# An attention prologue rebuilt: norms per tile over 128 partitions, query and key products first, first shifts sent straight to their rows

### Which function is being tuned?

```python
xn = layernorm(x)                                   # x: 1 x 2048 x 128, float32
q, k, v = split(xn @ W_attn.T + b_attn)             # 16 heads of 8
att = softmax(where(causal, q @ k.T / sqrt(8), -inf))
attention = (att @ v) @ W_proj.T + b_proj
probs = softmax(xn @ choice_w.T)                    # 8 experts
G, I = top_k(probs.T, 512)
h = silu(xn[I] @ w1)                                # 128 -> 256
ffn = scatter_add(G * (h @ w2))                     # 256 -> 128
out = x + attention + ffn
```

### What does the change do?

- Loads: the first chunk of x, then the weights, then the other chunks. The weights' transposes are copied out by ScalarE, not VectorE.
- Products: queries and keys of a chunk first, value products later, in banks of their own; the router's logits are spread between them.
- Norms: a product per tile of 128 tokens places 8 tiles of 16 heads on 128 partitions, so one reduction takes the maxima of all tiles. They are transposed into a row of one partition, where a running maximum over the tiles is made in four steps; two small products turn it back into a column, which is the scale of the square root. The flag comes from the same row, and the all-reduce on GpSimd is gone.
- Splitting: part and remainder are made from the product's bank, per chunk, in three pieces (chunk 0, chunk 1, chunks 2 and 3).
- Shifts: those of the first group and chunk go by 16 transfers of one row each straight into `q_aug`; the others go to DRAM by two transfers. The constant rows of `q_aug` and `k_aug` are filled by transfers, and the memset of the whole `k_aug` on GpSimd is gone.

In the diff new code is kept, and most of the code that it replaces, which stands above, is cut.

```diff
-    PIECES = [(0, N), (N, T)]
+    PIECES = [(0, N), (N, 2 * N), (2 * N, T)]
...
+        most = sb("most", [P, 2, 2])
...
+        NB = P // H
+        head_sel = sb("head_sel", [P, 2 * P - H], BF16)
+        bound = sb("bound", [P, 2, P])
+        shift = sb("shift", [P, 2, P], BF16)
...
-        N_PIECE_DMAS = [2 * 3 + 2, 2 * 2 * 3 + 1]
+        N_PIECE_DMAS = 2 * 3
...
-            for c in range(NC):
+            def load_x(c):
                 sp.dma_start(x_sb[:, TPC * c:TPC * (c + 1), :], x_t[:, TPC * c:TPC * (c + 1), :])\
                   .then_inc(s_x[c], 16)
+            load_x(0)
             sp.dma_start(w_rows[:, 0:3, :], w_attn.rearrange("(i p) c -> p i c", p=P)).then_inc(s_w, 16)
             sp.dma_start(w_rows[:, 3, :], w_proj).then_inc(s_w, 16)
             sp.dma_start(cw_rows[:, :], choice_w).then_inc(s_w, 16)
+            for c in range(1, NC):
+                load_x(c)
             with nc.allow_non_contiguous_dma("a bias per partition"):
                 sp.dma_start(b_qk[:, :], b_attn[0:2 * C].rearrange("(i p) -> p i", p=P)).then_inc(s_bias, 16)
             sp.dma_start(b_v[:, :], b_attn[2 * C:3 * C].partition_broadcast(P)).then_inc(s_bias, 16)
             sp.dma_start(b_o[:, :], b_proj.partition_broadcast(P)).then_inc(s_bias, 16)
-            sp.wait_ge(s_const, 1)
...
+            sp.wait_ge(s_const, 2)
+            sp.dma_start(shift_rows[:, 1:NSH, :].rearrange("h i (c t) -> h (i c) t", t=N),
+                         zeros[:, :].unsqueeze(1).broadcast_to([H, (NSH - 1) * NC, N])).then_inc(s_shiftsent, 16)
+            for a in range(2):
+                sp.dma_start(q_aug[HALF * a + ROWS + 1:HALF * a + KR, :, chunk(0)],
+                             zeros[0:NSH - 1, :].unsqueeze(1).broadcast_to([NSH - 1, HG // 2, N]))\
+                  .then_inc(s_stage_q[0], 16)
+                sp.dma_start(k_aug[SHIFTS[a], :, :].rearrange("r p (m t) -> r (p m) t", t=P),
+                             ones_pp[0:NSH, :].unsqueeze(1).broadcast_to([NSH, HG // 2 * NT, P]))\
+                  .then_inc(s_ones, 16)
+            def store_part(i, side, part):
                 rows = [r for r, p in enumerate((K_PART, Q_PART)[side]) if p == part]
                 step = rows[1] - rows[0] if len(rows) > 1 else 1
-                a, b = cols or PIECES[i]
-                sp.wait_ge(s_cast[side][i], part + 1)
+                a, b = PIECES[i]
+                for c in range(a // N if part < 2 else b // N - 1, b // N):
+                    sp.wait_ge(s_cast[side][c], part + 1)
                 sp.dma_start(part_rows[side, :, rows[0]:rows[-1] + 1:step, a:b],
                              parts[:, side, part, a:b].unsqueeze(1).broadcast_to([P, len(rows), b - a]))\
-                  .then_inc(done, 16)
-            def store_parts(i, some, done, cols=None):
-                for part in some:
+                  .then_inc(s_dram[i], 16)
+            def store_parts(i):
+                for part in range(3):
                     for side in range(2):
-                        store_part(i, side, part, done, cols)
-            store_parts(0, range(3), s_dram[0])
+                        store_part(i, side, part)
+            store_parts(0)
...
+            store_parts(1)
+            sp.wait_ge(s_dram[0], 16 * N_PIECE_DMAS)
             stage_products(sp, 0, chunk(0), s_stage_q[0])
             stage_k(sp, 0, chunk(0), s_stage_k[0])
-            store_shifts(1, s_dram[1])
+            sp.wait_ge(s_shift, 1)
+            for h in range(HG):
+                for n in range(TPC):
+                    sp.dma_start(q_aug[HALF * (h % 2) + ROWS:HALF * (h % 2) + ROWS + 1, h // 2, P * n:P * (n + 1)],
+                                 shift[H * n + h:H * n + h + 1, 0, :]).then_inc(s_stage_q[0], 16)
+            for i in range(2):
+                sp.dma_start(shift_rows[:, 0, i * T // 2:(i + 1) * T // 2].rearrange("h (m t) -> m h t", t=P),
+                             shift[:, i, :]).then_inc(s_shiftsent, 16)
+            store_parts(2)
+            sp.wait_ge(s_shiftsent, 16 * (1 + 2))
             sp.wait_ge(s_flag, 1)
             loose = sp.value_load(flag[0:1, 0:1], min_val=0, max_val=1)
...
-            store_parts(1, range(3), s_dram[1], (N, 2 * N))
-            sp.wait_ge(s_dram[1], 16 * (N_PIECE_DMAS[1] - 6))
+            sp.wait_ge(s_dram[1], 16 * N_PIECE_DMAS)
             stage_q(sp, 0, chunk(1), s_stage_q[1])
             stage_k(sp, 0, chunk(1), s_stage_k[1])
-            store_parts(1, range(3), s_dram[1], (2 * N, T))
-            sp.wait_ge(s_dram[1], 16 * N_PIECE_DMAS[1])
+            sp.wait_ge(s_dram[2], 16 * N_PIECE_DMAS)
             for c in range(2, NC):
                 stage_q(sp, 0, chunk(c), s_stage_q[c])
                 stage_k(sp, 0, chunk(c), s_stage_k[c])
...
-            pool.memset(kk_tile[:, :, :], 0.0).then_inc(s_const, 1)
-            pool.memset(ones_pp[:, :], 1.0).then_inc(s_const, 1)
+            step(pool.affine_select(out=head_sel[:, :], in_=head_sel[:, :], compare_op=ALU.is_ge, fill=0.0,
+                                    base=D * (P - H), pattern=[[-D, 2 * P - H]], channel_multiplier=1))
+            pool.affine_select(out=head_sel[:, :], in_=head_sel[:, :], compare_op=ALU.is_ge, fill=0.0,
+                               base=D - 1 - D * (P - H), pattern=[[D, 2 * P - H]], channel_multiplier=-1)\
+                .then_inc(s_const, 1)
             pool.memset(v_grp[:, 0, :, :, D:], 1.0).then_inc(s_const, 1)
-            pool.memset(k_aug[:, :, :], 1.0).then_inc(s_const, 1)
...
+            pool.wait_ge(s_xn, NC)
...
+            pool.memset(sel_sum[:, :, :, :, :], 0.0).then_inc(s_const, 1)
+            for i in range(NP):
+                pool.wait_ge(s_dram[i], 16 * N_PIECE_DMAS)
...
+            def square(c, side):
+                act.activation(sq[:, side, chunk(c)], flat(3 * (c % 2) + 1 - side), ACT.Square,
+                               bias=b_qk[:, 1 - side:2 - side]).then_inc(s_sq, 1)
+            def first_part(c, side):
+                act.activation(parts[:, side, 0, chunk(c)], flat(3 * (c % 2) + 1 - side), ACT.Identity,
+                               bias=b_qk[:, 1 - side:2 - side]).then_inc(s_cast[side][c], 1)
+            def squares_and_parts(c):
+                act.wait_ge(s_qkv_ps, c + 1)
+                for side in range(2):
+                    square(c, side)
+                    first_part(c, side)
+            def second_parts(side):
+                for c in range(2, NC):
+                    act.wait_ge(s_rem[side][c], 1)
+                    act.activation(parts[:, side, 1, chunk(c)], (kT, qT)[side][:, chunk(c)], ACT.Copy)\
+                       .then_inc(s_cast[side][c], 1)
             deviation(0)
+            act.wait_ge(s_wt_ps, 1)
+            act.activation(wT[:, :, :], flat(0).rearrange("p (i c) -> p i c", i=4), ACT.Copy).then_inc(s_wt, 1)
+            act.activation(cwT[:, :], flat(1)[:, 0:E], ACT.Copy).then_inc(s_wt, 1)
             deviation(1)
             copy_xnT(0)
             deviation(2)
+            copy_xnT(1)
             deviation(3)
...
+            act.wait_ge(s_bias, 48)
+            squares_and_parts(0)
+            copy_xnT(2)
+            copy_xnT(3)
+            squares_and_parts(1)
+            squares_and_parts(2)
+            act.wait_ge(s_qkv_ps, NC)
+            square(NC - 1, 0)
+            square(NC - 1, 1)
+            first_part(NC - 1, 0)
+            first_part(NC - 1, 1)
+            act.wait_ge(s_norm, 2 * NC)
+            act.wait_ge(s_keycol, 1)
+            for i in range(2):
+                act.activation(bound[:, i, :], flat(7)[:, (2 + i) * P:(3 + i) * P], ACT.Sqrt,
+                               scale=key_col[:, i:i + 1]).then_inc(s_mb, 1)
             act.wait_ge(s_ident, 1)
             act.activation(unread[:, :], ident[:, 0:1], ACT.Exp)
-            for side in range(2):
-                cast(side, 1, 1)
+            second_parts(0)
+            second_parts(1)
             act.sem_inc(s_exp, SB)
             act.sem_inc(s_pfree, PB)
             act.wait_ge(s_lmax, 1)
             act.activation(r_p[:, :, :], r_p[:, :, :], ACT.Exp).then_inc(s_lexp, 1)
-            act.wait_ge(s_shift, 2)
...
+            def remainder(c, side):
+                dve.wait_ge(s_cast[side][c], 1)
+                dve.scalar_tensor_tensor(out=(kT, qT)[side][:, chunk(c)], in0=flat(3 * (c % 2) + 1 - side),
+                                         scalar=b_qk[:, 1 - side:2 - side], in1=parts[:, side, 0, chunk(c)],
+                                         op0=ALU.add, op1=ALU.subtract).then_inc(s_rem[side][c], 1)
+            def second_part(c, side):
+                dve.wait_ge(s_rem[side][c], 1)
+                dve.tensor_copy(parts[:, side, 1, chunk(c)], (kT, qT)[side][:, chunk(c)])\
+                   .then_inc(s_cast[side][c], 1)
+            def third_part(side, a, b):
+                for c in range(a // N, b // N):
+                    dve.wait_ge(s_cast[side][c], 2)
```

(260 more changed lines are left out.)

44 lines of the change are left out of this document (8 added, 36 removed).

### What does the profiler show before the change?

The page is one execution under the profiler, slowest core; times in us unless marked ns, Lnnn a source line. Parts: engine busy times, 40 slices in busy tenths (PEclk is TensorE's granted clock), DMA queues, the critical chain, the costliest instruction groups (busy, mean ns, idle before and its releaser), DMA issues.

```text
span 353.7 us, 6205 instructions
## 1 busy us (share of the span) xinstructions
PE 307.8 (87%) x2430; PEld 105.9 (30%) x2430; DVE 187.6 (53%) x406; ACT 289.1 (82%) x328; POOL 123.2 (35%) x122
## 2 busy tenths in 40 slices
PE   1885759888899899986999799999999999999982
PEld 0542712212112332321232242423233242423262
DVE  5939965777957969540317334152236343443054
ACT  1197858889999999995999679898999989899920
POOL 8410200760000000058838548384836006241500
PEclk9999558899999999996999989999999999999999
DMA  6026269498111301014325414143424304050319
GB/s 179 0 92 206 58 204 374 132 209 104 55 34 36 100 30 56 2 60 124 98 79 96 124 20 87 38 63 107 59 74 97 75 30 65 1 95 0 32 44 257
DMA packets 35745, 31.78 MB, mean 90 GB/s; under 512 B 3704, under 2 KB 30544, under 8 KB 35712
## 3 DMA queue, kind: packets, MB, share of 16 engines
q1 hardware_dynamic: 27248, 24.00, 21.5%
q0 software_dynamic: 8464, 7.35, 13.7%
HBM read 14.36 MB, written 16.97 MB: 89 GB/s over the span
## 4 chain that ended last, share of the span: by engine, by line
PE 52%; DVE 16%; ACT 14%; issue 7%; DMA 5%; POOL 2%; SPq 2%; ACTq 0%; DVEq 0%
PE bank L1234 26%; PE bank L1216 13%; ACT probs L743 11%; PE bank L1290 5%; DVE probs L1057 3%; PE bank L1283 3%; PE bank L1276 1%; DMA xn<-total_dram 1%; POOL parts L627 1%; DVE passed L942 1%; DVE above L954 1%; DMA x_sb<-in_L_attn_x_dram 1%; PE bank L1142 1%; DVE y_acc L1078 1%; DMA product_dram<-parts 1%
## 5 line engine op out<-in xcount | busy, mean ns | idle before, releaser
L743 ACT ACTIVATE probs<-bank 128x1024 f32<-128x1024 f32 x272 | 256.0, 1053 | 26.3 <-PE bank L1216 21.3
L1234 PE MATMUL bank<-probs,v_grp 128*32 128x512 f32 (+3 forms) x1280 | 150.7, 553 | 9.9 <-DVE probs L1057 8.3
L1216 PE MATMUL bank<-q_aug,k_aug 51*128 51x512 bf16 (+3 forms) x640 | 89.8, 360 | 3.9 <-ACT probs L743 2.0
L652 POOL DMA_INDIRECT total_dram<-m_space,token x32 | 51.9, 1620 | 73.6 <-DVE m_space L1043 66.3
L1057 DVE TENSOR_TENSOR probs<-probs,causal 128x512 f32<-128x512 f32 (+1 forms) x80 | 45.6, 592 | 41.8 <-ACT probs L743 41.6
L627 POOL DMA_INDIRECT parts<-xn_dram,token x32 | 33.0, 1030 | 86.0 <-DVE gate L1024 76.5
L1216 PEld LDWEIGHTS bank<-q_aug,k_aug 51*128 51x128 bf16 x640 | 22.1, 95 | 118.9 <-ACT probs L743 85.1
L1234 PEld LDWEIGHTS bank<-probs,v_grp 128*32 128x32 f32 x1280 | 27.3, 109 | 61.3 <-issue 34.7
L1033 DVE COPY m_space<-bank 128x512 f32<-128x512 f32 x16 | 11.0, 690 | 27.7 <-PE bank L1283 27.7
L1043 DVE TENSOR_TENSOR m_space<-bank,gate 128x512 f32<-128x512 f32 x8 | 5.5, 690 | 32.0 <-PE bank L1290 32.0
L1290 PE MATMUL bank<-w_x,hT 128*128 128x128 f32 x128 | 19.2, 295 | 2.9 <-DVE hT L1036 2.9
(11 more groups left out here) (133 smaller groups left out, 216.8 us busy)
## 6 DMA issues: line engine op xcount, KB each, us to landing
y_dram<-y_acc SPq DMA_DIRECT2D x16, 256.0 KB
q_aug<-product_dram SPq DMA_DIRECT2D x32, 96.0 KB
k_aug<-product_dram SPq DMA_DIRECT2D x32, 96.0 KB, 2.2
w_x<-in_L_ffn_w_dram POOLq DMA_DIRECT2D x16, 128.0 KB
product_dram<-parts SPq DMA_DIRECT2D x4, 384.0 KB, 3.1
product_dram<-parts SPq DMA_DIRECT2D x6, 256.0 KB, 3.2
product_dram<-parts SPq DMA_DIRECT2D x2, 768.0 KB, 5.1
x_sb<-in_L_attn_x_dram SPq DMA_DIRECT2D x4, 256.0 KB, 4.1
```

The source lines that it names most:

```text
L652: pool.indirect_dma_start(total_dram, bass.IndirectOffsetOnAxis(ap=token[:, e, t:t + 1], axis=0), y_exp[:, e % 2, t, :], None, compute_op= ...
L743: act.activation(dst, src, ACT.Exp, scale=SCALE).then_inc(s_exp, 1)
L1216: last = pe.matmul(scores[(NU * g + u) % SB][:, a, at:at + width], k_aug[HEAD_ROWS[a], p, j * P:(j + 1) * P], q_aug[HEAD_ROWS[a], p, c * N ...
L1234: last = pe.matmul(acc[32 * h:32 * h + 32, first:first + width], v_grp[:, g % 2, j, h, :], probs[:, (NS * g + k) % PB, h, at:at + width], ...
```

### How long did it take before?

| What | Before |
|---|---|
| median of 3 runs | 355.49 us |
| profiled execution, its own time | 355.48 us |
| span of its profile | 353.7 us |
| TensorE matmul busy | 307.8 us (87%) |
| ScalarE busy | 289.1 us (82%) |
| VectorE busy | 187.6 us (53%) |
| GpSimd busy | 123.2 us (35%) |
| granted TensorE clock, 12 to 34 us | 1.00 |
| granted TensorE clock, 34 to 44.5 us | 0.53 |
| granted TensorE clock, 44.5 to 53.3 us | 0.50 |

### Did it help?

The edit cost 2.1% of the run time.

The changed kernel takes 362.25 us (median of 8 runs, 361.4 to 363.38), the kernel before 354.59 us on the same chip (8 runs). The ratio is 1.0214, 95% interval 1.0194 to 1.0235: 7.7 us slower, where 2.5 us faster was forecast.

A forecast was written before the change was run, and what follows sets the result against it. Up to about 67 us a relay, not a full engine, sets the start; 0 to 3 us from the second chunk's start plus 1.2 us from the third's, about 2.5 us in all, gives 353.0 us, range 349.5 to 356.5.

The forecast's parts named there:

- ScalarE would get its first product 2 us earlier: Start of the kernel: both early delays go, so squares begin from about 16.3 us instead of 18.52, 2 us earlier.
- the shifts would be ready near 36 us: Bound before the first scores: norms, reduction, eight or so small VectorE steps and the root end near 36 us.
- TensorE's wait of 1.23 us for the third chunk: TensorE at 66.97 us, waiting for the third chunk: this wait can be won, 1.2 us of gain.
- The step that failed: the price of an issue: Direct rows of shifts: sixteen transfers at 0.3 us of issue each, first scores at about 43 us, 1.5 us earlier.
- The second step: the six stores and the flag: Second chunk's start: six stores ahead of its loads, which land at 50 to 53 us; gain 0 to 3 us.
- The third step: only the start counts: Beyond about 67 us: ScalarE's exponentials and TensorE's products set the pace, untouched, so only a shift of their start counts.
- The named risk: Second chunk's loads queue behind last piece's 3 MB; its scores start near 55 us, kernel 357 us; slower overall 0.20.

### Why was the prediction wrong?

**The main cause.** The changed kernel is slower because the sync engine, which issues one transfer after another, gets 16 single-row transfers of shifts and then six stores to issue, and a flag to read, before the second chunk's loads. The shifts were ready at 35.74 us, but the rows' issues ran until 47.54, the stores' until 55.37, and the loads began at 57.54; the second chunk's scores moved from 53.29 to 60.29 us. Of these 7.0 us 6.4 are left where the exponentials then run on (16 of them in one piece start at 83.09 us, before at 76.72), of 7.7 us that the kernel lost in all. With the 16 rows sent by 8 transfers the loss fell from 7.7 to 2.7 us; with the loads ahead of the stores it fell to 2.1; with both the kernel took 351.8 us and was 3.0 us faster than before; with the rows sent by way of DRAM, and the stores still ahead of the loads, it took 354.8 us, the same as before.

**What was right.** The prediction said that ScalarE would get its first product 2 us earlier and that the shifts would be ready near 36 us. Both came: in the changed kernel the first norm of four tiles takes 1.12 us instead of 3.31, ScalarE gets its first product at 15.80 us (16.3 forecast, 18.52 before), and the shifts are ready at 35.74 us. The flag is ready at 34.63 us instead of 41.05. TensorE's wait of 1.23 us for the third chunk, put down as a gain, is gone. That this is worth something shows only where fewer transfers and the loads first come together, 3.0 us; that this is near the 2.5 us forecast is no confirmation, since the forecast was for the order with the stores first.

**The step that failed: the price of an issue.** The rows were put at 0.3 us each, from two loads of shift rows out of DRAM that took 0.60 us in the kernel before. A transfer of one row from SBUF to SBUF took 0.59 us, and with two issues of 1.3 and 1.45 us among them the 16 took 11.77 us where 4.8 were forecast. First scores came at 48.67 us, not 43. The price belonged to another shape of transfer, and it was multiplied by 16: these 7.0 us are the largest part of the 10.2 us between the forecast (2.5 us faster) and the outcome (7.7 us slower).

**The second step: the six stores and the flag.** The loads of the second chunk were to land at 50 to 53 us, behind six stores that the prediction gave no price of their own. Counted from the end of the rows (40.8 us by the forecast) that left 9 to 12 us; it took 12.7 (47.54 to 60.25 us), so 0.5 to 3.5 us were missing. The six stores took 6.25 us of issue, where six of this size took 6.80 in the kernel before; reading the flag and the branch took another 2.2 us, for which the forecast had no term. That the price of the rows was not the whole error shows in the kernel that sends them by 8 transfers: its rows took 4.32 us, less than the 4.8 forecast, and still its second chunk's scores began at 53.72 us, no earlier than in the kernel before, and it was 2.7 us slower than that, not 2.5 us faster.

**The third step: only the start counts.** The prediction took everything behind the prologue to be untouched, so that only a shift of its start would count. From 77 to about 155 us the exponentials do keep their distance to those of the kernel before. But in the profiles of the changed kernel and its four variants another 1.3 to 2.8 us were lost behind that. Part of it is the last store to `y_dram`, which took 3.04 to 3.88 us to land and 2.19 in the kernel before. Each profile is one execution, and the cause stays open.

**The named risk.** The prediction held a slower outcome possible, at 357 us, with the second chunk's loads queued behind the 3 MB of the last piece in the DMA queue. Issuing these loads ahead of the stores did take away 5.6 us, but the mechanism was another. In the changed kernel GpSimd stops waiting for the stores at 58.59 us, so they had landed by then, and the load that the scores waited for landed 1.45 us after its issue, no later than in the kernel before (1.52 us). The timeline of the changed kernel and the chain of the kernel before have

```profile
58.59 0.55 POOL L604 TENSOR_SCALAR half_gate<-r_p 128x128 f32<-128x128 f32 x1 [40.68 <-DMA product_dram<-parts]
...
51.72 1.52 DMA q_aug<-shift_dram
```

The wait was in front of the issue, on the engine that issues, and not in the queue behind it. Whether a full queue makes the issue of the stores itself longer (0.42 and 0.60 us for the first two of six, 1.14 to 1.32 us for the others) was not tested.

**The clock.** TensorE's granted clock was 0.54 of full speed (that is near the lower level, 1.2 GHz) from 53.3 to 66 us, where it was 0.93 before. TensorE had stood idle for 6.49 us of waiting there; with the loads put first, and without that wait, the same stretch has 0.85. What the lower clock costs by itself was not measured.

### What carries over to other kernels?

Transfers issued by one engine are a serial program with a price per transfer; where a change adds many small ones, add up their issue times on that engine in program order, with the price of the nearest shape in the trace, and look at what stands behind them. Loads that the next stage waits for belong ahead of stores that are needed later. A detour through DRAM is worth saving only if the direct way does not cost more issues: here two loads, behind two stores that both kernels have, beat sixteen direct transfers by 7.7 us, each taken against the kernel before. A gain at the start is not yet a gain at the end: look at both in the trace.

### What did the runs show of the hardware that was not expected?

Two rows in one transfer were cheaper to issue than one: 0.47 us for most of the transfers with two rows, 0.59 us with one. The chains of waits of the kernel with 8 transfers of two rows and of the changed kernel (start, duration, what) have

```profile
37.36 0.47 SPq L467
...
37.10 0.59 SPq L467
```

The traces list the packets that moved these rows. In the changed kernel they are 256 packets of 16 bytes and 256 of 4 bytes for the 16 transfers, so a row of 128 elements (256 bytes) went in 16 pieces, with one packet of 4 bytes for each; with 8 transfers they are 16 packets of 256 bytes and 16 of 4 bytes, so a pair of rows went in 2 pieces. The totals agree: 36,754 packets against 36,274, and 16 x 32 - 8 x 4 = 480 is the difference.

The Trainium skill, page "DMA: Bandwidth & Descriptors", section "Why a DMA increments its semaphore by 16 and not by 1", states a rule for such pieces: the number of DMA engines is the largest up to 16 that divides the slowest dimension that is not 1, on both sides. By that rule the row of 128 elements goes to 16 engines and the pair of rows to 2; the packets of these two traces agree, with 16 pieces and 2. Whether the cutting is what makes the single row dearer to issue was not tried.
